# A decoder layer on one core: zeros behind the stack loads, y behind the second exponential, slots sorted a step later, and transposed rows stored for the experts

## The diff under test

In the self stage the two zero stores of a batch (they clear the sums of the experts) go from the end of the step, behind the store of y, to behind the stack loads and the residual store of the step. In the cross stage ScalarE computes y behind the second exponential and no more behind the first; the copy of the transposed y goes behind the third exponential. The slots are no longer sorted at the end of the step but at the start of the next one, behind its first maximum. The transposed y, now in three buffers, is also stored to memory, and the feed forward loads it; TensorE's transposes and ScalarE's copies of x in the feed forward fall away.

```diff
 # SyncE, self step
                 if R.on:
                     sp.dma_start(res_rows[R.n], y_res[:, R.slot, :, :]).then_inc(s_bst[R.slot], 16)
...
+                if O.on:
...
+                    for rows in moe_rows:
+                        sp.dma_start(rows[O.n], zeros[:, :, :]).then_inc(s_zero, 16)
                 yield
...
                 if O.on:
                     sp.wait_ge(s_y, O.n + 1)
                     sp.dma_start(y_rows[O.n], y_sb[:, O.slot, :, :]).then_inc(s_stored[O.slot], 16)
...
-                    for rows in moe_rows:
-                        sp.dma_start(rows[O.n], zeros[:, :, :]).then_inc(s_zero, 16)
 # SyncE, cross step
                     sp.dma_start(cy_rows[R.n][:, :, 0:DM], y_sb[:, R.slot, :, :]).then_inc(c_stored[R.slot], 16)
+                if R.on:
+                    sp.wait_ge(c_r2, R.n + 1)
+                    sp.dma_start(yT_out[R.n], x2T[:, R.slot, :, :]).then_inc(c_tst[R.slot], 16)
                 yield
 # ScalarE, cross step
                 if S.on:
                     cross_exp(S, 0)
+                if A.on:
+                    act.wait_ge(c_xtp, A.n + 1)
...
+                    act.activation(cxT[:, :, :].rearrange("p f n -> p (f n)"), p_k[:, :], ACT.Copy).then_inc(c_xT, 1)
+                yield
+                if S.on:
+                    cross_exp(S, 1)
                 if R.on:
                     act.wait_ge(c_sh, R.n + 1)
...
                         ins = act.activation(y_sb[:, R.slot, c, :], y_sum[:, c, :], ACT.Identity,
                                              bias=shift[:, c:c + 1], scale=crstd[:, c:c + 1])
                     ins.then_inc(c_y, 1)
-                if A.on:
...
-                    act.activation(cxT[:, :, :].rearrange("p f n -> p (f n)"), p_k[:, :], ACT.Copy).then_inc(c_xT, 1)
-                yield
-                if S.on:
-                    cross_exp(S, 1)
-                if R.on:
-                    act.wait_ge(c_r2p, R.n + 1)
...
-                    act.activation(x2T[:, :, :].rearrange("p f n -> p (f n)"), p_q[:, :], ACT.Copy).then_inc(c_r2, 1)
                 if A.on and not shared(A):
                     copy_k(A)
                 yield
...
                 if S.on:
                     cross_exp(S, 2)
+                if R.on:
+                    act.wait_ge(c_r2p, R.n + 1)
...
+                    act.activation(x2T[:, R.slot, :, :].rearrange("p f n -> p (f n)"), p_q[:, :], ACT.Copy).then_inc(c_r2, 1)
+                if S.on:
                     cross_copy_round(S, 0)
 # VectorE, cross step
-            def slots(R):
+            def positions(R):
                 dve.wait_ge(c_pos, R.n + 1)
                 dve.tensor_tensor(key[:, :, :], ..., mask[:, :, :], ALU.mult).then_inc(c_key, 1)
-                n_key = held(dve, R.n + 1)
+            def sort_slots(Q):
+                n_key = held(dve, Q.n + 1)
                 dve.wait_ge(c_key, n_key)
                 for tc in range(TC):
                     ins = dve.max(key_8[:, tc, :], key[:, tc, :])
...
                 if M.on:
                     cross_reduce(M, EARLY)
+                if Q.on:
+                    sort_slots(Q)
                 if O.on:
                     cross_normalise(O, 3)
...
                 if R.on:
-                    slots(R)
+                    positions(R)
 # feed forward: SyncE, TensorE, ScalarE
+                    sp.dma_start(xT[:, t % 3, :, :], x2T[t]).then_inc(s_x[t % 3], 16)
...
-                if not second and t < n_batches:
-                    pe.wait_ge(s_x[t % 3], 16 * (t // 3 + 1))
...
-                            mm = pe.transpose(p_x[:, f * T + tc * P:f * T + (tc + 1) * P],
-                                              x_sb[:, t % 3, tc, f * P:(f + 1) * P], ident[:, :])
...
-                    pe.wait_ge(s_xT, t + 1)
+                    pe.wait_ge(s_x[t % 3], 32 * (t // 3 + 1))
...
-                if not second and t < n_batches:
-                    act.wait_ge(s_xp, t + 1)
...
-                    act.activation(xT[:, t % 2, :, :].rearrange("p f n -> p (f n)"), p_x[:, :], ACT.Copy)\
-                       .then_inc(s_xT, 1)
```

More of the change, by code:

```diff
@@ L99, in run_both, with attention @@
         whole(cross_step(lambda lag, t=t: At(t, t, lag, n_batches, shift)))
-def attention(nc, n_batches, x_in, xT_in, W, ctxT_in, CW, consts, y_out, res_out, z_out, table, moe):
+def attention(nc, n_batches, x_in, xT_in, W, ctxT_in, CW, consts, y_out, res_out, z_out, yT_out, table, moe):
     LAGS = 6
@@ L281, in attention @@
         shift = sb("cross_shift", [P, TC])
-        x2T = sb("cross_x2T", [P, FC, T])
+        x2T = sb("cross_x2T", [P, 3, FC, T])
         gate_e = sb("cross_gate_e", [P, TC, N_EXP])
@@ L410, in attention @@
         c_tk = sem("cross_token_chain")
+        c_tst = [sem(f"cross_x2T_stored{p}") for p in range(3)]
         c_pst = [sem(f"cross_prob_stored{p}") for p in range(3)]
@@ L488, in step @@
                         cross_loads()
+                if O.on:
+                    if opens(O):
+                        sp.wait_ge(s_sp, 1)
+                        sp.dma_start(table.rearrange("(c e) o -> c (e o)", e=N_EXP), spare[:, :]).then_inc(s_table, 16)
+                        for m in moe:
+                            sp.dma_start(m[N_TOK:N_TOK + CAP, :], zeros[0:CAP, 0, :]).then_inc(s_zero, 16)
+                    for rows in moe_rows:
+                        sp.dma_start(rows[O.n], zeros[:, :, :]).then_inc(s_zero, 16)
                 yield
@@ L594, in _ @@
                 sp.wait_ge(c_pst[p], 16 * len(range((p - n_batches) % 3, n_batches, 3)))
+                sp.wait_ge(c_tst[p], 16 * len(range((p - n_batches) % 3, n_batches, 3)))
         @block.tensor
@@ L949, in cross_step @@
                         for f in range(FC):
-                            mm = pe.matmul(p_q[:, tc * N_EXP:(tc + 1) * N_EXP], x2T[:, f, tc * P:(tc + 1) * P],
+                            mm = pe.matmul(p_q[:, tc * N_EXP:(tc + 1) * N_EXP], x2T[:, R.slot, f, tc * P:(tc + 1) * P],
                                            w_r[:, f, :], start=(f == 0), stop=(f == FC - 1))
@@ L1210, in cross_step @@
                     cross_exp(S, 0)
+                if opens(A):
+                    act.wait_ge(c_wts, 16 * C_N_LOADS)
+                if A.on:
+                    act.wait_ge(c_xtp, A.n + 1)
+                    if past(A.n, 1):
+                        act.wait_ge(c_qp, A.n)
+                    act.activation(cxT[:, :, :].rearrange("p f n -> p (f n)"), p_k[:, :], ACT.Copy).then_inc(c_xT, 1)
+                yield
+                if S.on:
+                    cross_exp(S, 1)
                 if R.on:
@@ L1222, in cross_step @@
                     ins.then_inc(c_y, 1)
-                if opens(A):
-                    act.wait_ge(c_wts, 16 * C_N_LOADS)
-                if A.on:
-                    act.wait_ge(c_xtp, A.n + 1)
-                    if past(A.n, 1):
-                        act.wait_ge(c_qp, A.n)
-                    act.activation(cxT[:, :, :].rearrange("p f n -> p (f n)"), p_k[:, :], ACT.Copy).then_inc(c_xT, 1)
-                yield
-                if S.on:
-                    cross_exp(S, 1)
-                if R.on:
-                    act.wait_ge(c_r2p, R.n + 1)
-                    if past(R.n, 1):
-                        act.wait_ge(c_lg, R.n)
-                    act.activation(x2T[:, :, :].rearrange("p f n -> p (f n)"), p_q[:, :], ACT.Copy).then_inc(c_r2, 1)
                 if A.on and not shared(A):
@@ L1249, in cross_step @@
                     cross_exp(S, 2)
+                if R.on:
+                    act.wait_ge(c_r2p, R.n + 1)
+                    if past(R.n, 3):
+                        act.wait_ge(c_lg, R.n - 2)
+                        act.wait_ge(c_tst[R.slot], 16 * R.turn)
+                    act.activation(x2T[:, R.slot, :, :].rearrange("p f n -> p (f n)"), p_q[:, :], ACT.Copy).then_inc(c_r2, 1)
+                if S.on:
                     cross_copy_round(S, 0)
@@ L1510, in slots @@
                 ins.then_inc(c_k8, 1)
[L1511 to L1514, removed]
+                dve.wait_ge(c_k8, Q.n + 1)
+                if past(Q.n, 3):
+                    dve.wait_ge(c_scat[Q.slot], 16 * TC * TOP * Q.turn)
+                dve.tensor_scalar(slot_i[:, Q.slot, :, :], key_8[:, :, 0:TOP], 1.0, None, ALU.subtract)\
                    .then_inc(c_slot, 1)
@@ L1781, in attention, with feed_forward @@
     nc.all_engine_barrier()
-def feed_forward(nc, outer, n_batches, W, C, x2, table, moe, out):
+def feed_forward(nc, outer, n_batches, W, C, x2, x2T, table, moe, out):
     n_tok = n_batches * T
@@ L1835, in feed_forward @@
         xg = sb("xg", [CAP, NX, EJ, ROW])
-        xT = sb("xT", [P, 2, FC, T])
+        xT = sb("xT", [P, 3, FC, T])
         xgT = sb("xgT", [P, 2, EJ, FC, CAP])
@@ L1852, in feed_forward @@
         neg_half = sb("neg_half", [P, FT])
-        p_x, p_xg, p_he, p_y, p_ye = (bank(f"p{n}") for n in range(5))
```

(24 more changed lines are left out.)

## What the kernel has to compute

```python
def decoder(x, ctx):                        # x 32x256x256, ctx 32x120x256, fp32
    x = layernorm(x + self_attention(x))    # 16 heads of 16, rotary
    x = layernorm(x + cross_attention(x, ctx))  # two softmaxes per head: a1 - lam * a2
    return layernorm(x + ffn(x))

def ffn(x):                                 # 64 experts, 6 per token, at most 96 tokens each
    scores = sigmoid(x @ router.T)
    top = top_k(scores + expert_bias, 6)
    slot = position of the token in its expert's list, in order of tokens
    out = scatter_add(weight * (gelu(x[token] @ w1[e]) @ w2[e]))
    return out + gelu(x @ sw1.T) @ sw2.T    # every token takes the shared expert
```

## The kernel as it stood

| what | value |
|---|---|
| time, median of 3 runs (lowest to highest) | 2150.83 us (2146.6 to 2154.68) |
| time of the profiled execution | 2145.2 us |
| its span | 2143.4 us, mean granted TensorE clock 0.895 |
| busy: TensorE, VectorE, ScalarE, GpSimd | 83%, 60%, 51%, 59% of the span |
| 300 to 500 us (self attention) | TensorE busy 182.55 of 200 us, clock 0.96, DMA share 0.73, 173 GB/s |
| 1200 to 1300 us (cross attention) | TensorE busy 82.30 of 100 us, clock 0.88, DMA share 0.57, 106 GB/s |
| 1700 to 1800 us (end of attention, start of the experts) | TensorE busy 32.70 of 100 us, clock 0.56, DMA share 0.15, 42 GB/s |
| 1900 to 2000 us (feed forward) | TensorE busy 100.00 of 100 us, clock 1.00, DMA share 0.70, 160 GB/s |
| 2060 to 2080 us (its end) | TensorE busy 15.28 of 20 us, clock 0.83, DMA share 0.70, 232 GB/s |
| `expert_sums<-att_zeros` | 64 transfers of 256.0 KB |
| `ffn_x_sb<-x_and_gates` | 32 transfers of 256.0 KB |

### Profiler output for the unedited kernel

The page is one execution under the profiler, slowest core; times in us unless marked ns, Lnnn a source line. Parts: engine busy times, 40 slices in busy tenths (PEclk is TensorE's granted clock), DMA queues, the critical chain, the costliest instruction groups (busy, mean ns, idle before and its releaser), DMA issues. The chain is left out here.

```text
span 2143.4 us, 45303 instructions
## 1 busy us (share of the span) xinstructions
PE 1773.7 (83%) x14688; PEld 1239.2 (58%) x14688; DVE 1280.8 (60%) x2887; ACT 1101.7 (51%) x1733; POOL 1271.3 (59%) x1303
## 2 busy tenths in 40 slices
PE   3889999999999887988888888888887725999975
PEld 2566666666666654555554555555554314888864
DVE  3666666666666666777677777777776421222264
ACT  2556666666666556665555566655665401222244
POOL 4666665666666422365666666656665573777465
PEclk7899999999999999988889888988898757999988
DMA  5577767767767756555545445555453004777575
GB/s 124 129 177 193 178 163 185 171 148 196 173 168 181 172 132 132 102 104 105 102 92 98 88 87 103 103 103 103 91 92 69 20 14 118 172 168 172 130 252 194
DMA packets 313148, 284.18 MB, mean 133 GB/s; under 512 B 79602, under 2 KB 298548, under 8 KB 303824
## 3 DMA queue, kind: packets, MB, share of 16 engines
q1 hardware_dynamic: 290512, 269.78, 54.0%
q0 software_dynamic: 22528, 13.03, 4.0%
HBM read 178.89 MB, written 102.79 MB: 131 GB/s over the span
## 5 line engine op out<-in xcount | busy, mean ns | idle before, releaser
L1336 DVE TENSOR_REDUCE att_nmax<-self_p_mx 128x2 f32<-128x512 f32 x512 | 329.0, 687 | 241.5 <-PE self_p_mx L622 241.3
L1692 POOL DMA_INDIRECT slot_table<-att_cross_tok_i,att_cross_slot_i x384 | 383.0, 998 | 145.9 <-issue 108.2
L1426 DVE TENSOR_REDUCE att_cross_nmax<-self_p_mx 128x8 f32<-128x960 f32 x256 | 295.6, 1155 | 169.3 <-PE self_p_mx L822 135.0
L1073 ACT ACTIVATE att_probs<-self_p_sc 128x1024 f32<-128x1024 f32 x256 | 261.2, 1020 | 108.5 <-PE self_p_sc L610 106.3
L1166 ACT ACTIVATE att_probs<-self_p_sc 120x1024 f32<-120x1024 f32 x256 | 261.5, 1021 | 62.1 <-PE self_p_sc L804 33.9
L622 PE MATMUL self_p_mx<-att_k_stack,att_q_stack 96*128 96x256 bf16 x1024 | 165.6, 283 | 74.9 <-DMA att_k_stack<-self_k_parts 69.1
L822 PE MATMUL self_p_mx<-att_k_stack,att_q_stack 48*128 48x120 bf16 x2048 | 110.2, 229 | 97.8 <-DVE att_cross_nmax L1426 66.3
L840 PE MATMUL self_p_pv<-att_probs,att_v_aug 120*32 120x256 f32 x2048 | 185.7, 438 | 4.6 <-ACT att_o_raw L1176 3.6
L610 PE MATMUL self_p_sc<-att_q_stack,att_k_stack 99*128 99x256 bf16 x1024 | 160.5, 280 | 10.3 <-ACT att_probs L1073 10.0
L622 PEld LDWEIGHTS self_p_mx<-att_k_stack,att_q_stack 96*128 96x128 bf16 x1024 | 98.1, 100 | 104.7 <-DMA att_k_stack<-self_k_parts 39.5
L822 PEld LDWEIGHTS self_p_mx<-att_k_stack,att_q_stack 48*128 48x128 bf16 x2048 | 74.5, 101 | 143.6 <-DVE att_cross_nmax L1426 92.4
(11 more groups left out here) (177 smaller groups left out, 3698.0 us busy)
## 6 DMA issues: line engine op xcount, KB each, us to landing
att_q_stack<-self_q_parts SPq DMA_DIRECT2D x64, 256.0 KB, 5.7
expert_sums<-att_zeros SPq DMA_DIRECT2D x64, 256.0 KB
att_q_stack<-cross_q_parts SPq DMA_DIRECT2D x128, 128.0 KB
ffn_w<-in_ffn_w SPq DMA_DIRECT2D x64, 256.0 KB
ffn_m_sb<-expert_sums SPq DMA_DIRECT2D x32, 512.0 KB, 5.6
self_q_parts<-att_parts SPq DMA_DIRECT2D x32, 384.0 KB, 2.8
self_k_parts<-att_parts SPq DMA_DIRECT2D x32, 384.0 KB, 3.8
att_k_stack<-self_k_parts SPq DMA_DIRECT2D x32, 384.0 KB, 8.1
```

What stands on the lines that cost most here:

```text
L1073: act.activation(probs[:, g % 4, :], p_sc[:, :, :].rearrange("p b n -> p (b n)"), ACT.Exp, scale=SCALE).then_inc(s_exp, 1)
L1336: dve.tensor_reduce(nmax[:, M.slot, :, m], p_mx[:, m % 2, :].rearrange("p (c k) -> p c k", c=TC), AX_X, ALU.max, negate=True).then_inc(s_r ...
L1426: dve.tensor_reduce(cnmax[:, M.slot, :, :, 2 * m:2 * m + 2].rearrange("p c e h -> p e h c"), p_mx[:, :, 0:4 * KEYS].rearrange("p e (x k) - ...
L1692: pool.indirect_dma_start(out=table[:, :], out_offset=bass.IndirectOffsetOnAxis(ap=slot_i[:, Q.slot, tc, k:k + 1], axis=0), in_=tok_i[:, Q ...
```

## On the chip

Run time went down by 2.5%.

The changed kernel takes 2098.77 us in the median of 4 runs (2087.32 to 2105.42), against 2152.76 us for the kernel before (2146.6 to 2154.77). The ratio is 0.9748, with a 95% interval of 0.9698 to 0.9798, so 54 us or 2.5% are gained. The profiled execution has a span of 2093.9 us (2143.4 before).

What follows compares the result with a forecast made beforehand. It took TensorE's waits for late stack loads (self), TensorE and VectorE waiting on each other (cross) and busy TensorE (feed forward) as bounds; 30, 18 and 14 us sum to 62 of 2151, about 2090 us, range 2055 to 2130.

Steps and rivals of the forecast that it cites:

- cross term: Cross stage: sorting behind the first maximum frees about 0.9 us, part returns; 0.6 us a step, some 30 steps: 18 us.
- Self stage, forecast 30 us: Self stage: zeros behind the stack loads return most of 1.4 us in each of 32 steps: 30 us.
- the 1.4 us of wait per step: Self stage: TensorE idles mainly for late stack loads, 24.3 us in 400, over about 17 steps.
- its path to a slower time: Zeros only shift the self stage's wait; later y costs 32 us in cross steps, against 14 us gained: 2169 us; slower 0.05.
- half idle DMA: Cross stage: the added store of the transposed y meets a DMA that is half idle.
- Feed forward, forecast 14 us: Feed forward: TensorE never idle until 2040 us, so 96 transposes there give back 14.4 us; net 14 us.
- The mis-sized term: End of feed forward: last 100 us move about 235 GB/s; seven or so extra 256 KB loads cost what remaining transposes save.

Runs made afterwards that it cites:

- the stored rows: Kernel before plus only the transposed y stored by the cross stage and loaded by the feed forward, old order and zeros' place: 2131.32 us, ratio 0.9914.
- the whole new order alone: Kernel before with y behind the second exponential, its transpose's copy behind the third, slots sorted a step later, nothing stored: 2144.53 us, ratio 0.9997.

## Looking back

### Why the prediction was right in sum and wrong in its cross term

The forecast was 62 us from three terms, 30 from the self stage, 18 from the cross stage and 14 from the feed forward, and 2090 us; measured were 54 us and 2098.77 us (2152.76 before). The main cause of the gain is the place of the zero stores: with them alone moved, the kernel took 2120.03 us against 2150.36, that is 30 us. Most of the rest is the stored rows, which alone gave 19 us; the 5 us that are left lie within the interval of the whole (43 to 65 us). The failed step is the cross term: the whole new order alone gave a ratio of 0.9997 (0.9964 to 1.0029). That the total came near is partly luck: the feed forward gave 5 us more than its term.

**Self stage, forecast 30 us.** The prediction said that the zeros stand between the stored parts and the stack loads in SyncE's queue and hold TensorE up. That was right. The last store of the maxima's rows went from 782.3 to 750.4 us with all changes and to 750.6 us with the zeros alone. With the zeros taken to the cross stage it was 748.0 us, so it was the place and not the bytes. How the place acts was not as given, though. The prediction reckoned with 2.2 us in which the DMA engines move the zeros; but the stack loads of k took a median of 8.6 us from issue to landing with the zeros ahead of them, 8.7 us with the zeros behind and 8.5 us without zeros in the stage. What changed is when SyncE issues them: 4.9 us after the store of the parts on average before and 3.4 us with the zeros behind, because SyncE no longer spends its time on the issue of the zeros there (1.9 us in one step of the kernel before). The step became shorter by as much, 21.4 us where it was 23.0. The Trainium skill (DMA: Bandwidth & Descriptors, Queues, rings and completion order) says that on each DMA engine the descriptors of a queue row are consumed in ring order. These traces show no cost of that order for the stack loads: 8.6 us to landing with the zeros ahead of them, 8.7 us without.

Nor did the forecast's measure come back as it was counted. It had most of the 1.4 us of wait per step return, but TensorE's wait for the stacks fell only from 24.3 us in 17 steps to 14.6 us in 18, 0.6 us a step. The other part is shorter recorded work: the three main kinds of matmuls of the stage took 475.1 us before and 461.2 us after, while the granted clock from 100 to 700 us went from 0.96 to 0.99. That the sum of 30 us fits the 31.9 us of the trace is therefore in part luck.

**Cross stage, forecast 18 us.** The prediction split the order into a sort that frees 0.9 us and a y that "itself comes no earlier", so that its transposes set the pace, and took 0.6 us a step. The first half was right, and too small: the sort alone let the first maximum start 0.8 us earlier, a step took 27.70 us where it was 28.45, and the kernel took 2124.49 us against 2149.14, about 25 us less. The second half was the error: y does not merely stay where it is, it starts 0.7 us later (2.75 us after the positions' multiply where it was 2.03), because ScalarE runs the second exponential first. Before the change TensorE came to the transposes of y too late to see this: y moved alone took 2153.73 us against 2149.14, a ratio of 1.0011 (0.9989 to 1.0032), and TensorE waited 2.9 us before those transposes from 900 to 1600 us. With the sort out of its way TensorE already waits 10 us there, and with y later as well 21 us: the third maximum starts 6.38 us after the multiply with the sort alone and 7.59 us with both, and a step takes 28.43 us again. The two edits do not add: a gain of 25 us, a loss that is hardly measurable, and together nothing. The prediction named the risk in its path to a slower time, with 1 us a step for y, but did not charge it in the sum.

Waiting is the smaller part of this. In 25 steps of each kernel TensorE ran the same 5825 matmuls. With the sort alone they took 13.5 us less recorded busy time (577.30 us where it was 590.76), at a granted clock of 0.89 where it was 0.88, and the idle time fell by only 5.2 us; with y later as well all three were back. In one step of the kernel before, TensorE was busy for 1.95 of 3 us, then for 0.64 and 0.34 us of the next two, and the granted clock fell to 0.50, that is 1.2 GHz, for the six microseconds behind. With the sort alone 12 of 25 steps took less than 27.6 us, with the whole order 6 of 25 and before 3. The Trainium skill (TensorE: Matmul & The Clock Gate, HAM oscillation) describes the pattern, a loop whose wait in each round lets the clock drop, so that the next work starts at half rate; the step of the kernel before agrees with it, with waits for VectorE and ScalarE in the place of its DMA waits. That the added store would meet a half idle DMA was right: with the stored rows alone the cross maxima spread over 899.5 us, with the zeros alone over 900.2.

**Feed forward, forecast 14 us.** The transposes gave what they took while TensorE had no idle time, and the prediction was right there in kind. The mis-sized term is the end: it held that the last 100 us move about 235 GB/s and that extra loads there cost what the last transposes save. In the trace of all changes the stretch behind the last scatter fell by 19.9 us (373.8 to 353.9): TensorE's busy time in it fell by 19.7 us, as much as all 128 transposes had taken, and its idle time stayed (56.8 and 56.6 us). So the extra loads show no cost. The rate was no limit: in the last 100 us before it was 226 GB/s at a DMA share of 0.69, and after the change the end moved 301 GB/s at 0.91 for 40 us. By the named waits, what held the end up was an order of work on ScalarE: it waited 23.1 us for stores of the output, the copies of x stood behind that, and TensorE waited 14.6 us for them. No run changed that order by itself. Without copies that wait is gone; 12 us of wait for ScalarE's hidden rows came in addition over the stage (5.9 to 17.9 us). The stored rows alone gave 19 us in the medians, interval 13 to 24.

### What to carry to other kernels

A transfer that nobody waits for belongs behind the ones that somebody waits for. Here its place in SyncE's program was worth 30 us, and taking its bytes out of the stage gave nothing more that is clear of the noise. Ask first whether a late load lands late or is issued late: the time from issue to landing tells. When two edits act in the same round of a pipeline, ask of each what it costs once the other has worked: moving y was nearly free on the old kernel and ate the whole gain of the sort on the new one. A rate read from a stretch is a limit only if the share there was near full; before taking it as one, look for a wait in program order that throttles the same stretch.

### What the runs showed of the hardware

The DMA engines moved 301 GB/s at a share of 0.91 in the end of the feed forward, where 173 GB/s at 0.73 in the self stage extrapolate to 237: a rate at full share that is read from one mix of transfers does not hold for another. Issuing two zero stores of 256 KB took 1.9 us of SyncE's time in the self step looked at, while the stack loads behind them landed 8.6 us after their own issue, no later than without zeros ahead (8.7 and 8.5 us). And removing 18.8 us of recorded waits in the self stage came with 13.9 us less recorded time of the same matmuls, at a granted clock of 0.99 where it was 0.96. In the cross stage the same 5825 matmuls took 577.30 us of recorded busy time with the sort moved and 590.76 us before.
